# Scale and shift of the routing layer norm, moved from VectorE to ScalarE

**Profile.** How to read it: one execution, slowest core, us unless ns; L and a number is a source line. 1 busy time by engine, 2 the same in 40 slices (tenths; PEclk the granted TensorE clock), 3 DMA queues, 4 the chain that set the end, 5 groups by cost and what they waited for, 6 DMA issues and landing times.

```text
span 1749.0 us, 26446 instructions
## 1 busy us (share of the span) xinstructions
PE 1618.2 (93%) x8992; PEld 1098.4 (63%) x8992; DVE 904.8 (52%) x2086; ACT 830.7 (47%) x1018; POOL 573.4 (33%) x829
## 2 busy tenths in 40 slices
PE   7979999899898999989987989999999999999987
PEld 5743357533476334763336777778888888888875
DVE  7865349753399533994547557562212212212356
ACT  3567745677455775557764333332222222222353
POOL 0014420244201443005445344554343444434110
PEclk9999999899999999999999999999999999999998
DMA  9200000400003000032006444434897897886697
GB/s 360 86 36 1 0 1 1 97 1 0 1 1 85 13 0 1 1 85 61 15 26 177 149 170 154 164 134 160 239 235 201 211 266 204 205 254 151 181 230 185
DMA packets 89065, 198.52 MB, mean 114 GB/s; under 512 B 13071, under 2 KB 13199, under 8 KB 87040
## 3 DMA queue, kind: packets, MB, share of 16 engines
q1 hardware_dynamic: 61440, 135.52, 22.7%
q0 software_dynamic: 27520, 61.61, 17.4%
HBM read 130.25 MB, written 77.79 MB: 119 GB/s over the span
## 4 chain that ended last, share of the span: by engine, by line
PE 62%; DVE 21%; issue 7%; ACT 7%; DMA 2%; POOL 1%; DVEq 0%; ACTq 0%; POOLq 0%; SPq 0%
PE ps_att L467 14%; PE ps_ffn L69 7%; PE ps_ffn L71 7%; PE ps_ffn L70 7%; PE ps_att L442 7%; PE ps_ffn L1404 7%; PE ps_ffn L1415 3%; ACT probs L532 3%; DVE ss L753 3%; PE ps_att L480 2%; PE ps_ffn L1394 2%; PE ps_att L69 1%; PE ps_att L70 1%; PE ps_att L71 1%; DVE kT L805 1%
## 5 line engine op out<-in xcount | busy, mean ns | idle before, releaser
L532 ACT ACTIVATE probs<-ps_att,tau_sb 128x1024 f32<-128x1024 f32 (+1 forms) x320 | 338.9, 1115 | 117.9 <-PE ps_att L442 117.6
L343 POOL TENSOR_TENSOR probs<-probs,tri 128x128 f32<-128x128 f32 x512 | 227.1, 468 | 360.4 <-ACT probs L532 358.4
L467 PE MATMUL ps_att<-probs,v_now 128*33 128x512 f32 (+3 forms) x1536 | 281.8, 495 | 0.3
L855 DVE COPY sums<-ps_att 33x512 f32<-33x512 f32 x128 | 87.9, 687 | 222.8 <-PE ps_att L467 220.8
L442 PE MATMUL ps_att<-qT,kT 128*128 (+4 forms) x768 | 167.5, 339 | 34.7 <-ACT probs L532 25.5
L69 PE MATMUL ps_ffn<-hT_now,weights 128*128 128x512 f32 x384 | 172.8, 450 | 15.9 <-DVE prod_sh L1602 10.2
L1232 POOL DMA_INDIRECT tok<-pair,cell x128 | 134.4, 1050 | 127.3 <-DVE cell L1659 90.7
L467 PEld LDWEIGHTS ps_att<-probs,v_now 128*33 128x33 f32 x1536 | 76.8, 111 | 153.9 <-issue 126.7
L69 PE MATMUL ps_att<-weights,hT_hi 128*128 128x512 f32 x384 | 164.0, 427 | 7.3 <-issue 3.2
L1276 POOL DMA_INDIRECT acc<-y,tok_tab x64 | 102.0, 1593 | 207.9 <-DMA acc<-y,tok_tab 146.1
L442 PEld LDWEIGHTS ps_att<-qT,kT 128*128 (+1 forms) x768 | 62.6, 99 | 167.9 <-issue 107.7
(11 more groups left out here) (198 smaller groups left out, 2860.1 us busy)
## 6 DMA issues: line engine op xcount, KB each, us to landing
w_gu<-in_L_ffn_Wg SPq DMA_DIRECT2D x64, 256.0 KB, 3.0
w_gu<-in_L_ffn_Wu SPq DMA_DIRECT2D x64, 256.0 KB, 3.5
w_d<-in_L_ffn_Wd SPq DMA_DIRECT2D x64, 256.0 KB, 4.2
hT<-hT_route SPq DMA_DIRECT2D x7, 2048.0 KB, 6.5
hT_now<-hT POOLq DMA_DIRECT2D x7, 2048.0 KB, 10.6
out<-att POOLq DMA_DIRECT2D x16, 512.0 KB, 6.4
h<-h_sh SPq DMA_DIRECT2D x8, 1024.0 KB, 5.3
acc<-acc SPq DMA_DIRECT2D x8, 1024.0 KB, 9.1
```

The lines of the kernel that those rows point to most:

```text
L343: last = pool.tensor_tensor(block_at, block_at, tri[:], ALU.mult)
L467: last = pe.matmul(ps[s * ODD:s * ODD + VW, BANK_SUM + f, col:col + n * P], v_now[:, slot, s, kb, :], probs[:, (2 * g + s) % GROUPS, at:at ...
L532: act.activation(probs[:, i % GROUPS, 0:width], ps[:, (i % 2) * GB:(i % 2 + 1) * GB, :].rearrange("p a b -> p (a b)")[:, 0:width], ACT.Exp ...
L855: dve.tensor_copy(sums[rows, f * BANK:(f + 1) * BANK], ps[rows, BANK_SUM + f, :]).then_inc(sums_done, 1)
```

**Timings so far.**

- time, median of 3 runs: 1755.12 us (1750.87 to 1762.09)
- the profiled execution, its time: 1750.78 us
- its span: 1749.0 us
- mean granted TensorE clock: 0.975
- TensorE busy: 1618.2 us (93%)
- VectorE busy: 904.8 us (52%)
- ScalarE busy: 830.7 us (47%)
- chain that ended last: PE 62%, DVE 21%, issue 7%, ACT 7%, DMA 2%, POOL 1%
- busy from 1045 to 1080 us: PE 31.12, DVE 24.34, ACT 12.45 of 35 us
- norm into `h2` (L1589), DVE: 28 instructions, median 546 ns, 953.0 to 1160.2 us

**Computes.**

```python
def _layernorm(x, axis=-1, eps=1e-05):
    m = jnp.mean(x, axis=axis, keepdims=True)
    v = jnp.var(x, axis=axis, keepdims=True)
    return (x - m) / jnp.sqrt(v + eps)
...
    x = L0_attn_x
    x = x + _layernorm(_L0_attn_ref(_layernorm(x, axis=-1), ...), axis=-1)
    x = x + _layernorm(_L0_ffn_ref(_layernorm(x, axis=-1), ...), axis=-1)
...
# in _L0_ffn_ref, flat is the normed x, 4096 rows of 512
    logits = flat @ Wr + router_bias
    topk_scores, topk_idx = jax.lax.top_k(jax.nn.softmax(logits, axis=-1), K)
    ...                                      # K = 4 of 64 experts for each row
    hs = jax.nn.silu(jnp.einsum('nd,sdh->nsh', flat, Sg)) * jnp.einsum('nd,sdh->nsh', flat, Su)
    out = out + jnp.einsum('nsh,shd->nd', hs, Sd)
```

**Patch.** ScalarE writes `h2`, as `rstd * x1 + shift`, in four instructions (one for each tile of 128 rows), one tick after VectorE's step. VectorE works out `rstd` as before and then `shift = -mean * rstd`, 128x4. The waits for the place in `h2` go to ScalarE with the write; VectorE waits, before it makes the next `rstd`, for the last group's rows to be written. ScalarE's instructions of a tick stand in this order: shared experts (`gate`, `hidden_hi`, `take_out`), weights, square root, the new step, the high parts.

```diff
+            def normalise_rows(g):
+
+                act.wait_ge(rows_shift, g)
+                act.wait_ge(hT_psum, g * GT)
+                if g > 1:
+                    act.wait_ge(h2_out, (g - 1) * DMA)
+                for t in range(GT):
+                    act.activation(h2[:, t, :], x1[:, t, :], ACT.Identity, bias=shift[:, t:t + 1],
+                                   scale=rstd[:, t:t + 1]).then_inc(h2_ready, 1)
+
...
                 for r in group_at(k, ROOT):
                     ln_sqrt(r - 1)
+                for r in group_at(k, NORM + 1):
+                    normalise_rows(r)
...
             def ln(g):
-                dve.wait_ge(hT_psum, g * GT)
                 if g > 1:
-                    dve.wait_ge(h2_out, (g - 1) * DMA)
+                    dve.wait_ge(h2_ready, (g - 1) * GT)
                 ln_rstd(g - 1)
-                for t in range(GT):
-                    dve.tensor_scalar(h2[:, t, :], x1[:, t, :], mv[:, t, 0:1], rstd[:, t:t + 1],
-                                      ALU.subtract, ALU.mult).then_inc(h2_ready, 1)
+                dve.scalar_tensor_tensor(shift[:], mv[:, :, 0], -1.0, rstd[:], ALU.mult, ALU.mult).then_inc(rows_shift, 1)
```

More of the change, by code:

```diff
@@ L1086, in ffn_programs @@
         h2_ready, h2_out = sem("h2_ready"), sem("h2_out")
-        ln_ve, ln_root, ln_shift = sem("ln_ve_f"), sem("ln_root_f"), sem("ln_shift")
+        ln_ve, ln_root, ln_shift, rows_shift = (
+            sem(n) for n in ("ln_ve_f", "ln_root_f", "ln_shift", "rows_shift"))
         hT_psum, hT_hi_done, hT_done = sem("hT_psum2"), sem("hT_hi_done"), sem("hT_done")
```

**Effect.** Run time stayed within half a per cent, up by 0.39%.

| | before | after |
|---|---|---|
| time, median of 20 runs each | 1753.07 us | 1759.82 us |
| ratio, 95% interval | | 1.0039 (1.0027 to 1.0051) |
| span of the profiled execution | 1749.0 us | 1758.3 us |
| ScalarE busy | 830.7 us | 850.3 us |
| VectorE busy | 904.8 us | 893.8 us |

The account below looks back on a forecast made before the run. TensorE was taken to bound routing, held up by VectorE-ScalarE chains. Four groups at 0.7 to 1.5 us and one or two at 2 to 3 us summed to 7 us, cut to 5 us: 1760 us, likely 1751 to 1769.

Parts of the forecast that it names:

- Where it acts: Routing, about 940 to 1190 us: TensorE bounds it, held up by VectorE-ScalarE chains; row step on the path in some of seven groups.
- The durations: Row step, per group: 2.01 us off VectorE, four ScalarE instructions of 0.80 us (3.2 us) added, VectorE gains some 0.2 us.
- Group 4: In this group's chain: product about 1.8 us earlier, silu's end 1.5 us later, first normed tile at 1060.3 instead of 1058.5.
- The largest losses: One or two groups with silu or a high part right behind the row step, VectorE's rest not needed: 2 to 3 us each.
- The mis-sized term: Four routing groups losing 0.7 to 1.5 us each, with groups 3 and 5 on slack.
- The part taken off: In routing, TensorE's other waits take up a part of the summed 7 us, leaving 5 us.
- The other side: VectorE's late list causes the 9.8 us of waits; relief in four or five groups gives back 8 us: 1747 us; no separate chance.
- The level: Whole kernel: 1760 us, likely between 1751 and 1769; chance 0.92 of staying within 1%.

**Why the prediction was right, and which term of it missed.**

The main cause: the row step costs more of the path on ScalarE than it did on VectorE, because in ScalarE's fixed list it holds up what TensorE needs next, the shared experts' silu above all. The stretch of routing, from group 0's logits to the first expert's transposes, grew by 5.6 us (298.0 to 303.6 us), and with it the time (1753.07 to 1759.82 us, ratio 1.0039). With the step left out on both engines the stretch took 293.4 us, so the step cost 4.6 us of path on VectorE and costs 10.2 us on ScalarE. With the four instructions put on ScalarE as mere load, while VectorE still wrote the rows that are used as early as before, the stretch took 307.5 us; in groups 1, 2, 6 and 7 TensorE's third set of transposes, which waits until both engines have split the first set, then came as late as after the change, within 0.10 us. That shows ScalarE's load as the cause in these groups, and not rows that come late. More than half of the growth, 3.05 us, falls in group 7 alone. Moving that group's step behind one table load and one silu brought its interval from 34.40 back to 31.57 us (31.35 us before the change), so there the order is shown to be the cause. Which entry behind the step counts in the other groups is read from the traces and argued.

- *Where it acts.* I said that chains between VectorE and ScalarE hold up TensorE from 940 to 1190 us, and that the row step lies on them in some groups. Right: of the 9.3 us between the two profiles, 3.3 us lie ahead of the stretch, where both kernels do the same, 5.6 us in it and 0.4 us behind it. Group 5, where TensorE never waits, didn't grow.
- *The durations.* I took 0.80 us for a tile on ScalarE, from the same form in the final norm. It measured 0.801 us in the median, 2.93 us for the four, as they overlap slightly. The Trainium skill, "ScalarE: Activation LUTs", section "What ACT_TABLE_LOAD costs", gives 186 ns + 0.833 ns per element and about 93 ns for each per-partition operand; by it, an estimate for 512 columns and two such operands is 186 + 427 + 186 = 799 ns. The trace agrees, at 801 ns. For the silu, with no such operand, the same estimate is 613 ns and the trace has 598 ns; for the experts' output with a scale per row it is 706 ns and the trace has 689 ns.
- *Group 4.* I said the shared experts' product would start 1.8 us earlier and the silu end 1.5 us later, with the first rows 1.8 us later. Measured against the end of `rstd` on VectorE: 1.85 us earlier, 1.0 us later, and TensorE's first transposes 1.6 us later (+2.20 instead of +0.60 us). TensorE's third set of transposes came 0.95 us later in the group.
- *The largest losses.* I said up to 3 us where silu or a high part stands right behind the step and VectorE's relief isn't needed, and counted one or two such groups. There was one: group 7 lost 3.05 us. In group 2, where a copy of the output and then the high part stand behind the step, the loss was 0.50 us: the high part did start late, but TensorE waited for the rows only 0.59 us (0.24 us before).
- *The mis-sized term.* I counted four groups at 0.7 to 1.5 us, so 2.8 to 6.0 us. By the third set of transposes groups 1, 2, 4 and 6 lost 0.47, 0.51, 0.95 and 0.34 us, 2.3 us in all; only group 4 lies in my range. With group 7's 3.06 us that makes 5.3 us where I summed 7 us. I had also summed loosely: with groups 3 and 5 on slack only five groups are left, so four small losses and one large one fill them.
- *The part taken off.* I took 2 us off the 7 us, since TensorE's other waits would take them up. No run shows such a part: the five groups' losses add up to 5.3 us and the stretch grew by 5.6 us. The total of 5 us came out near because the term that was too high and the part taken off nearly cancel, which is luck.
- *The clock.* It wasn't in the sum. Group 6's interval shrank by 0.52 us though its third set came 0.34 us later, because before the change TensorE ran at the lower of its clock levels behind that set (granted clock 0.50 from 1131 to 1134 us), where nothing waited for another engine. Over the whole stretch such terms nearly cancelled in this pair of profiles; that too is chance.
- *The other side.* I named VectorE's late list as the cause of the 9.8 us of TensorE's waits, with 8 us to be had from its relief, so 1747 us. The list was late, but its relief alone is worth 4.6 us. Once ScalarE has the step, the relief counts in group 4 alone: with the old work put back on VectorE, into spare tiles, the third set came 1.9 us later there and no later in groups 1, 2, 5, 6 and 7; the stretch grew by 2.1 us, and the times don't tell it apart (ratio 1.0034 beside 1.0039).
- *The level.* 1760 us was predicted and 1759.82 us measured, within the range of 1751 to 1769 us. This agreement is closer than the sum behind it: the 1760 us started from the median of three runs, 1755.12 us, and the median of twenty is 1753.07 us, so the change was forecast at 5 us and measured at 6.8 us.

**What to carry to other kernels.**

Where engines take fixed turns, price a move by the receiver's list at the very place where the work goes in: what stands right behind it, and who waits for that. ScalarE was 47% busy and had 22 of 35 us free from 1045 to 1080 us, and still 20 us of work there cost 10 us of path. Place the moved step behind the short instruction that others wait for, above all where the receiver would otherwise wait idle for an operand or do a table load; one such shift of four ticks gave back 2.8 us of group 7's interval. The relief of the giving engine counts only where its list is still the one that ends last: 4.6 us before the move, and 1.9 us in one group after it. And to compare two profiles of a kernel that stalls, take the start of an instruction that waits for the chain in question: it repeated within 0.03 us where the interval around it moved by 1.2 us.

**What the runs showed of the hardware.**

- A stretch at TensorE's lower clock level cost time only where no wait came behind it. In group 4 of the changed kernel TensorE waited 3.01 us, came to its third set of transposes 27.73 us into the interval (at 1072.40 us) and then ran at the lower level, 1.2 GHz, until about 1075 us (granted clock 0.50 from 1073.20 to 1074.90 us). In the kernel with group 7's row step four ticks later, group 4 has the same instructions, the same wait of 3.01 us and its third set at 27.75 us (at 1070.35 us), but the lower level lasted until about 1076 us (granted clock 0.50 from 1071.10 to 1076.00 us): 37.39 instead of 36.18 us. In group 6 of that same kernel the lower level fell ahead of the third set (granted clock 0.53 from 1130.70 to 1134.00 us). TensorE then waited 0.38 us there instead of 1.95 us, and the interval took 34.74 us as in the changed kernel, with a mean granted clock of 0.95 beside 1.00. Group 5, without a wait, shows 1.00 and 29.24 to 29.27 us in every kernel.
- ScalarE needs no table load for the row step behind a square root: the four instructions start right behind aT_hi or the shift, and the one load of 1.28 us comes ahead of the next silu, as before the change (9 such loads between 940 and 1190 us in both). The Trainium skill, "ScalarE: Activation LUTs", section "Table sets: the hidden batching unit", has the identity and copy in every set; the trace agrees.
- The table load doesn't wait for the operand of the instruction it is for. Before the change a load ran from 979.75 to 981.03 us and the silu behind it started at 981.62 us, released by a matmul. So a wait for an operand can hide the load, if the instruction that needs the table is itself the next in the list.
